# An eight-core matmul chain with LayerNorm: x tiles loaded ahead of W, W's masks on GpSimd, W's column sums inside the first F loop

### Which function is being tuned?

```
xn = layernorm(x)                                  # x: 2 x 4096 x 4096
attn = einsum('ds,td->st', w1, w2) * sparse_mask   # "A", 4096 x 4096
y = gelu(einsum('bds,st->bdt', xn, attn) + b2)
f = einsum('bsh,oh->bso', xn, W * mask)
out = x + y + f
```

### What does the change do?

Four things move. (1) x tiles 0 to 7 are all loaded behind the last piece of w1 and ahead of W; before, tiles 0 and 1 went between pieces 48 and 53 of w1, tiles 2 to 5 behind w1, and tiles 6 and 7 behind W. (2) The eight mask multiplies of W (128x2048 bf16 each) go from VectorE to GpSimd. (3) The 32 matmuls that sum W's columns go, each ahead of its chunk's six F matmuls, into another bank (that of unit 12, ps5), whose last reader must have gone. (4) The statistics of tiles 0 and 1 go from inside the A stage behind it, group products 1 and 2 change places, the first six sparse mask loads wait for six used w1 pieces, and the loads of b2 and diag stand behind all of the sparse mask.

```diff
@@ group_at
-            for g in range(1, NGR):
-                if (i, c) == ((6, 8), (9, 24), (13, 8))[g - 1] if g < 4 else (i, c) == (4 * g, 16):
+            for g in range(2, NGR):
+                if (i, c) == ((9, 16) if g == 2 else (13, 8) if g == 3 else (4 * g, 24)):
                     return g
@@ y_product
                 bank_free(y_unit(i))
+                if i == EARLY:
+                    t.wait_ge(sumw_ev, 1)
@@ w_sum
                 if c == 0:
-                    t.wait_ge(small_ev, 2)
-                m = t.matmul(ps[7][:, :], onesb[:, :], WmT32[:, c, :],
+                    bank_free(2 * EARLY)
+                m = t.matmul(unit_bank(2 * EARLY)[:, :], onesb[:, :], WmT32[:, c, :],
@@ first F loop
             for c in range(SC):
                 if c % 4 == 0:
                     t.wait_ge(w_mask, c // 4 + 1)
+                w_sum(c)
                 for i in range(EARLY):
...
-                if c >= LAG:
-                    w_sum(c - LAG)
-            for c in range(SC - LAG, SC):
-                w_sum(c)
+                if c == 24:
+                    group_product(1)
@@ VectorE
-                if b == 6:
-                    statistics(0)
-                    statistics(1)
-            statistics(2)
-            statistics(3)
+            for j in range(4):
+                statistics(j)
             group_first(0)
             statistics(4)
-            mask(0)
-            mask(1)
             statistics(5)
-            mask(2)
             group_second(0)
-            for q in range(3, NQ):
-                mask(q)
             statistics(6)
             statistics(7)
             group_first(1)
-            for i in range(4):
+            group_second(1)
+            for i in range(EARLY):
                 f_evacuate(i)
-            group_second(1)
-            f_evacuate(4)
-            f_evacuate(5)
+            y_evacuate(6)
             statistics(8)
-            y_evacuate(6)
-            statistics(9)
             f_evacuate(6)
             y_evacuate(7)
+            statistics(9)
+            f_evacuate(7)
             statistics(10)
-            f_evacuate(7)
             statistics(11)
@@ ScalarE
             square(0)
+            raw(0)
             square(1)
+            raw(1)
+            column_sums_a()
             square(2)
-            raw(0)
-            raw(1)
-            column_sums(csA, 0)
+            raw(2)
             square(3)
-            raw(2)
+            raw(3)
             square(4)
-            raw(3)
+            raw(4)
             square(5)
-            raw(4)
             raw(5)
+            square(6)
             root(0)
@@ GpSimd
+            def mask(q):
+                g_.wait_ge(W_ld[q % 3], 16 * (q // 3 + 1))
+                g_.wait_ge(fm_ld[q % 3], 16 * (q // 3 + 1))
+                w = WmT[:, q * 2048:(q + 1) * 2048]
+                g_.tensor_tensor(w, w, fms[:, (q % 3) * 2048:(q % 3 + 1) * 2048],
+                                 ALU.mult).then_inc(w_mask, 1)
...
             for n in range(16, 64):
                 w1_load(n)
-                if n == 48:
-                    x_load(0)
-                elif n == 52:
-                    x_load(1)
-            for j in range(2, 6):
+            x_load(0)
+            g_.dma_start(out=perm[:, :], in_=perm_in[:, :]).then_inc(c_ld[2], 16)
+            for j in range(1, XS):
                 x_load(j)
+            w_load(0)
+            w_load(1)
+            w_load(2)
             for q in range(NQ):
-                w_load(q)
-            x_load(6)
-            x_load(7)
+                mask(q)
+                if q + 3 < NQ:
+                    w_load(q + 3)
@@ SyncE
+            sy.wait_ge(w1_used, 6)
+            for k in range(SC):
+                mask_load(k)
             sy.dma_start(out=b2B[:, :], in_=b2_in[:, :]).then_inc(c_ld[0], 16)
             sy.dma_start(out=diag[:, :], in_=diag_in[:, :]).then_inc(c_ld[1], 16)
-            for k in range(SC):
-                mask_load(k)
```

More of the change, by code:

```diff
@@ L24 @@
 NGR = RC // 4
-LAG = 12
 UB = 7
@@ L99, in build_program @@
         unit_mm = sem("unit_mm")
+        sumw_mm = sem("sumw_mm")
         small_mm = sem("small_mm")
@@ L104, in build_program @@
         ones_set = sem("ones_set")
-        w_mask = sem("w_mask")
         x_sum = sem("x_sum")
@@ L118, in build_program @@
         y_raw = sem("y_raw")
+        sumw_ev = sem("sumw_ev")
         sd_set = sem("sd_set")
@@ L123, in build_program @@
         gelu_done = sem("gelu_done")
+        w_mask = sem("w_mask")
         u_a = sem("u_a")
@@ L139, in build_program @@
         fms = aux.ap().bitcast(BF16)
-        xsq_late = w1r.ap()[:, 8192:16384].bitcast(F32)
-        xsq_early = WmT.ap()[:, 0:8192].bitcast(F32)
+        xsq = w1r.ap()[:, 8192:16384].bitcast(F32)
         def xt(j):
@@ L154, in xc @@
             return xt(j).rearrange("p (h k l) -> p h k l", h=8, l=4)[:, c // 4, :, c % 4]
-        def xsq(j):
-            return xsq_early if j < 2 else xsq_late
         def x_count(j):
@@ L203, in group_small @@
         def group_small(g):
-            return 1 if g == 0 else 2 + g
+            return 1 + g
         def tensor_program(t):
@@ L243, in w_sum @@
                 if c == 0:
-                    t.wait_ge(small_ev, 2)
-                m = t.matmul(ps[7][:, :], onesb[:, :], WmT32[:, c, :],
+                    bank_free(2 * EARLY)
+                m = t.matmul(unit_bank(2 * EARLY)[:, :], onesb[:, :], WmT32[:, c, :],
                              start=(c == 0), stop=(c == SC - 1))
                 if c == SC - 1:
-                    m.then_inc(small_mm, 1)
+                    m.then_inc(sumw_mm, 1)
             def group_product(g):
@@ L336, in a_accumulate @@
                                     ALU.add).then_inc(acc_op, 1)
[L338 to L343, removed]
             def sums(src, dst, read):
@@ L351, in squares_sum @@
                 v.wait_ge(x_sq, j + 1)
-                sums(xsq(j), S[:, 512 + (j % 4) * 128:512 + (j % 4 + 1) * 128], xsq_read)
+                sums(xsq, S[:, 512 + (j % 4) * 128:512 + (j % 4 + 1) * 128], xsq_read)
             def x_sums(j):
@@ L498, in square @@
                 s.wait_ge(x_ld[j % XS], x_count(j))
-                if j == 2:
+                if j == 0:
                     s.wait_ge(a_mm, 32)
-                elif j >= 1:
+                else:
                     s.wait_ge(xsq_read, j)
-                s.activation(xsq(j), xt(j), AF.Square).then_inc(x_sq, 1)
+                s.activation(xsq, xt(j), AF.Square).then_inc(x_sq, 1)
             def raw(i):
@@ L534, in prepare_w @@
                 if i == 0:
-                    s.wait_ge(small_ev, 3)
+                    s.wait_ge(sumw_ev, 1)
                 if i >= 2:
@@ L546, in gelu, with column_sums_a, column_sums_w @@
                 s.activation(ybs(i), ybs(i), AF.Gelu, scale=sti(i, RSTD)).then_inc(gelu_done, 1)
-            def column_sums(dst, n):
-                s.wait_ge(small_mm, n + 1)
-                s.activation(dst[:, :], ps[7][:, :], AF.Identity).then_inc(small_ev, 1)
+            def column_sums_a():
+                s.wait_ge(small_mm, 1)
+                s.activation(csA[:, :], ps[7][:, :], AF.Identity).then_inc(small_ev, 1)
+            def column_sums_w():
+                s.wait_ge(sumw_mm, 1)
+                s.activation(csW[:, :], unit_bank(2 * EARLY)[:, :],
+                             AF.Identity).then_inc(sumw_ev, 1)
             square(0)
+            raw(0)
             square(1)
+            raw(1)
+            column_sums_a()
             square(2)
-            raw(0)
-            raw(1)
-            column_sums(csA, 0)
+            raw(2)
             square(3)
-            raw(2)
+            raw(3)
             square(4)
-            raw(3)
+            raw(4)
             square(5)
-            raw(4)
             raw(5)
+            square(6)
             root(0)
@@ L567, in scalar_program @@
             prepare(1)
-            square(6)
+            square(7)
+            root(1)
+            column_sums_w()
+            prepare_w(0)
+            prepare_w(1)
             gelu(0)
@@ L572, in scalar_program @@
             prepare(3)
-            square(7)
+            prepare_w(2)
+            prepare_w(3)
             gelu(2)
             gelu(3)
[L576 to L580, removed]
             prepare(4)
             prepare(5)
+            square(8)
             prepare_w(4)
@@ L586, in scalar_program @@
             gelu(5)
-            square(9)
             prepare(6)
             gelu(6)
-            square(10)
+            square(9)
             prepare(7)
             gelu(7)
+            square(10)
             square(11)
@@ L642, in w_load @@
             def w_load(q):
-                if q == 0:
-                    g_.wait_ge(xsq_read, 2)
                 if q < 3:
@@ L682, in gpsimd_program @@
                 w1_load(2 * q + 1)
-            g_.dma_start(out=perm[:, :], in_=perm_in[:, :]).then_inc(c_ld[2], 16)
```

(17 more changed lines are left out.)

### What does the profiler show before the change?

One profiled execution on the slowest core, in us unless ns is written; L12 is line 12 of the kernel. 1 busy time (PEld: TensorE's weight loads), 2 busy tenths in 40 slices (PEclk: granted clock), 3 DMA queues, 4 the chain that ended last, 5 costly groups with the idle time before them and its releaser, 6 DMA issues.

```text
span 1207.0 us, 14368 instructions; the slowest of 8 cores (1205.0 to 1207.0 us)
## 1 busy us (share of the span) xinstructions
PE 1133.7 (94%) x5170; PEld 569.7 (47%) x5170; DVE 761.9 (63%) x548; ACT 445.0 (37%) x376; POOL 330.4 (27%) x355
## 2 busy tenths in 40 slices
PE   3879999599998969988999999999999999999998
PEld 1334444245553535544555555555555555555554
DVE  0002122066938798797978787787979787877840
ACT  0000000112325636454463736445454637364431
POOL 2101111001035614143231514142332315141331
PEclk9989999899998989998999999999999999999999
DMA  9999999999597956483847466473838374664100
GB/s 173 173 166 197 188 186 186 181 180 160 125 198 144 165 154 112 99 156 69 163 87 154 79 130 115 96 147 63 161 76 160 75 156 82 129 116 93 44 18 27
DMA packets 45429, 156.46 MB, mean 130 GB/s; under 512 B 5296, under 2 KB 5296, under 8 KB 37168
## 3 DMA queue, kind: packets, MB, share of 16 engines
q0 software_dynamic: 22032, 113.29, 57.7%
q1 hardware_dynamic: 23328, 42.26, 10.8%
HBM read 245.74 MB, written 16.78 MB: 217 GB/s over the span
## 4 chain that ended last, share of the span: by engine, by line
PE 67%; DMA 12%; DVE 10%; issue 5%; ACT 3%; POOL 3%; DVEq 0%; POOLq 0%; ACTq 0%
PE ps L228 28%; PE ps L235 27%; PE ps L282 11%; DMA w1r<-w_in 11%; DVE S L347 7%; ACT w1r L503 2%; DMA w2T<-x_in 2%; POOL yb L663 1%; PE ps L267 1%; POOL aux L676 1%; DVE Tq L373 1%; DVE R L375 1%; DVE aux L435 0%; POOL aux L671 0%; DVE WmT L342 0%
## 5 line engine op out<-in xcount | busy, mean ns | idle before, releaser
L347 DVE TENSOR_REDUCE S<-w1r 128x128 f32<-128x4096 f32 x78 | 342.6, 4410 | 14.0 <-ACT w1r L503 14.0
L228 PE MATMUL ps<-Ab,w2T 128*128 128x512 bf16 x1024 | 226.1, 379 | 0.0
L235 PE MATMUL ps<-WmT,w2T 128*128 128x512 bf16 x960 | 214.7, 382 | 5.9 <-DVE aux L435 5.9
L282 PE MATMUL ps<-w2T,w1r 128*128 128x512 bf16 x832 | 187.6, 388 | 19.2 <-DMA w1r<-w_in 18.9
L228 PEld LDWEIGHTS ps<-Ab,w2T 128*128 128x128 bf16 x1024 | 115.9, 113 | 105.1
L326 DVE TENSOR_TENSOR Ab<-ps,aux 128x512 bf16<-128x512 f32 x32 | 20.1, 684 | 222.8 <-PE ps L282 217.7
L235 PEld LDWEIGHTS ps<-WmT,w2T 128*128 128x128 bf16 x960 | 108.4, 114 | 105.6 <-issue 9.0
L676 POOL TENSOR_TENSOR aux<-aux,yb 128x512 f32<-128x512 f32 x64 | 81.4, 1272 | 248.1 <-ACT yb L546 246.0
L663 POOL TENSOR_TENSOR yb<-yb,tb 128x512 f32<-128x512 f32 x64 | 81.3, 1271 | 247.2 <-ACT tb L528 245.9
L503 ACT ACTIVATE w1r<-w2T 128x4096 f32<-128x4096 bf16 x32 | 115.9, 3623 | 84.8 <-DVE S L347 64.6
L347 DVE TENSOR_REDUCE S<-w2T 128x128 f32<-128x4096 bf16 x32 | 141.2, 4412 | 0.0
(11 more groups left out here) (64 smaller groups left out, 862.3 us busy)
## 6 DMA issues: line engine op xcount, KB each, us to landing
w1r<-w_in POOLq DMA_DIRECT2D x64, 512.0 KB, 24.0
w2T<-x_in POOLq DMA_DIRECT2D x32, 1024.0 KB, 11.4
xi<-x_in POOLq DMA_DIRECT2D x16, 1024.0 KB, 13.5
w1r<-x_in POOLq DMA_DIRECT2D x16, 1024.0 KB, 11.6
aux<-xres_in SPq DMA_DIRECT2D x64, 256.0 KB, 6.7
out_t<-aux SPq DMA_DIRECT2D x64, 256.0 KB, 7.3
aux<-sm_in SPq DMA_DIRECT2D x32, 256.0 KB, 15.6
w2T<-w_in POOLq DMA_DIRECT2D x8, 512.0 KB, 31.7
```

Source lines behind the costliest of these rows:

```text
L228: m = t.matmul(unit_bank(y_unit(i))[:, :], xc(i, c), Ab32[:, c, :], start=(c == 0), stop=(c == SC - 1))
L235: m = t.matmul(unit_bank(f_unit(i))[:, :], xc(i, c), WmT32[:, c, :], start=(c == 0), stop=(c == SC - 1))
L282: i = t.matmul(ps[(b % 2) * 4 + j][:, :], w1s[:, n % 8, dd, j * 128:(j + 1) * 128], w2T32[:, d, :], start=(d == 0), stop=(d == SC - 1))
L347: v.tensor_reduce(dst, src.rearrange("p (h k l) -> p k h l", h=8, l=4), AX.XY, ALU.add).then_inc(read, 1)
```

### How long did it take before?

| what | value |
|---|---|
| median of 3 runs | 1211.08 us (1209.01 to 1258.91) |
| profiled execution, its own time | 1208.43 us |
| profiled execution, span of the slowest core (core 3) | 1207.0 us |
| TensorE busy | 1133.7 us, 94% of the span |
| VectorE busy | 761.9 us, 63% |
| ScalarE busy | 445.0 us, 37% |
| GpSimd busy | 330.4 us, 27% |
| written by DMA | 156.46 MB, mean 130 GB/s |

### Faster or slower?

New time over old: 1.011, so slower.

The changed kernel took 1222.95 us (1222.09 to 1223.58, 4 runs) beside 1210.05 us before; the ratio is 1.011, 95% interval 1.009 to 1.013. It is slower by 13 us, where 15 us less was forecast. In some executions two or more cores have a lower granted clock (0.96 or less, the others 0.97 to 0.99) and take longer, so kernels are compared by executions, or by cores, without it. The profiled execution took 1223.58 us, its slowest core (core 6) has a span of 1222.0 us. TensorE's waits that the profile names add up to 83.2 us (38.7 + 25.9 + 9.2 + 6.7 + 2.2 + 0.3 + 0.2), where they were 69.2 before (27.0 and 18.9 for w1, 17.4 and 5.9 of the earlier trace rows): 14 us more, and the span is 15 us longer.

What follows compares the result with a forecast made beforehand. TensorE was taken to bound the kernel wherever it is fed, so its idle time counts. Waits falling (-19 us) and the F loop ending later (+4) gave -15 us, so 1196 us, range 1183 to 1214.

Steps and rivals of the forecast that it cites:

- The A stage: A stage, 210 to 250 us: TensorE's 12.5 us idle shrinks without two x tiles; A ends about 11 us earlier.
- The wait for x tile 0: Start of the y products: tile 0, behind the last w1 piece, costs a wait of about 5 us.
- The y products: After A: x tiles of 5.5 us transfer keep ahead of 7 us products, which end about 6 us earlier.
- The first F loop: Begins 9 to 10 us after the y products, runs at TensorE's pace, ends about 4 us later than before.
- GpSimd's mask: First F loop: 5.1 us estimated per 2048-column mask, less than the 6.05 us of its group of 28 matmuls.
- The strongest way to a slower kernel: First F loop: 9 us masks set the pace, 72 us against 48, time 1220 us; no chance of its own given.
- The step that failed: Behind the F loop: TensorE's waits for group statistics (17.4 us) and a bank (5.9) fall from 23.3 to about 4.
- the two terms of the forecast sum: Whole kernel: -19 us from statistics and bank waits, +4 us from the first F loop's later end, together -15 us.

### Why was the prediction wrong?

Forecast were 1196 us, 15 less than before; measured were 1222.95 beside 1210.05 us, 13 more.

**The main cause.** TensorE waits 33.7 us, where it waited 9.2, for the statistics of tiles 8 to 11, in the middle of F product 9. VectorE makes them 16.3 us later than before, for two reasons of about equal weight. The first is VectorE's order: the change puts the evacuation of y 6 ahead of statistics 8 and that of F 7 ahead of statistics 10. VectorE works in program order and idles 32.4 and 7.2 us ahead of these two 0.7 us operations, with reductions of 4.4 us behind them, of which the first could have begun at 398.0 us, when the square of tile 8 was there, and began at 409.3. It is shown from both sides. With VectorE's order put back alone, the changed kernel's wait fell by 8.4 us (ratio to before 1.004 where it was 1.011). With that order put into the kernel before (ScalarE's squares 9 and 10 had to follow), its wait grew by 8.4 us and its time by 8.1. The second is that ScalarE and GpSimd are late: ScalarE waits for W's column sums, at the end of the F loop, before it prepares tiles 2 and 3, so GpSimd, in program order too, issues the loads of tiles 8 to 13 at 382.8 and no longer at 370.6 us, and its adds and the stores that free residual buffers follow late. ScalarE's square of tile 8, too, ends 5.5 us later than before. With these two prepares put ahead, alone, the wait fell by 9.5 us (ratio 1.0036). With both, and ScalarE's squares of tiles 9 and 10 as before, it fell by 18.4 us, and the kernel, its masks still on GpSimd and its loads in the new order, was faster than before (0.9965).

The Trainium skill, page "PSUM — Partial Sum Buffer", section "Engine vs sequencer instructions", says that the queues of ScalarE, VectorE and GpSimdE are strictly first in, first out. The trace agrees for VectorE: the square of tile 8 was there at 398.0 us, and no reduction of it passed the evacuation that waited until 408.7.

**The A stage: right in kind, too small.** Forecast was that the 12.5 us of idle time between 210 and 250 us go and that A ends some 11 us earlier. They fell to 1.6 us, and A ended at 265.7 us, 15.0 before its old end at 280.7. The forecast counted the idle time alone: the granted clock of these 40 us was 0.83 before and 1.00 in the change, and each of the two runs of matmuls behind a wait had cost some 1.5 us more than at full pace (64 matmuls took 15.5 us, later 14.0).

**The wait for x tile 0: right in kind, too large.** It was given 5 us and took 2.2. The y products ended 10.9 us earlier than before (312.1 and 323.0), where 6 were forecast.

**The first F loop: right in its wait, wrong in its place and length.** The loop was to begin 9 to 10 us after the y products, 4 us later than before, to run at TensorE's pace of 48.4 us (eight groups of 6.05), and to end 4 us later than before. It began 9.2 us after the y products, but at 321.3 us, 1.5 us earlier than before (322.8). It took 51.7 us, since its first matmuls behind the wait ran at half pace (the granted clock from 320 to 340 us was 0.83, before 1.00). y product 6, which follows it, began at 373.0 us (before: 371.2), 1.8 us later. That the end comes near the forecast is in part luck: two misses of 5.5 us earlier and 3.3 us longer work against each other. All of the 10.9 us that were won up to the end of the y products are given back here, where TensorE waits for W's first mask (done at 321.0 us) and for the raw y that frees the sums' bank (320.0).

**GpSimd's mask: right in kind, 1 us too large.** The mask was estimated at 5.1 us from a float32 add of 1271 ns for 512 columns and takes 4.1, less than the 6.05 us of its 28 matmuls. The strongest way to a slower kernel, as the prediction named it, was a mask of 9 us, for a slower multiply or for sharing with VectorE; the mask was not that slow. Small VectorE operations did stretch beside GpSimd's (last section), but VectorE was early there and still idled 7.2 us ahead of the first F evacuation. The kernel got slower by a way that the prediction doesn't have:

**The step that failed** is the forecast that TensorE's waits for the group statistics (17.4 us) and for a bank (5.9 us) fall from 23.3 us to about 4, argued from the 35 us of reductions that tiles 8 to 11 still need. The bank's 5.9 us went. The statistics' 17.4 us became 38.7: 9.2 became 33.7, and a later wait of 8.2 became 4.6. So the two terms of the forecast sum, -19 for these waits and +4 for the end of the F loop, were +15.4 and +1.8; the span grew by 15.0 us. The prediction counted VectorE's work, masks gone and 35 us of reductions left, and gave its gaps no term. The work was counted rightly (eight reductions of 4.4 us, 35 us), but from the first to the last of them VectorE took 45.5 us (42.2 before), and it began the first 13.0 us later than before. Each operation of the new order should have been given the time at which its inputs are there. y 6 needs a GpSimd add behind the adds of six other tiles. That add ended at 408.3 us in the kernel before, in whose trace it could be read, and VectorE reached that point at 376.3 us now. An engine with less to do had come early to a wait that a neighbour sets.

**Not tried:** the masks back on VectorE alone, and W ahead of x. What they cost or give by themselves stays open. The runs show only that with both of them in place, and the orders of VectorE and ScalarE mended, the loss is gone.

### What carries over to other kernels?

When a change reorders an engine that works in program order, write beside each moved operation when its last input arrives and from whom, and put what is ready (here 4.4 us reductions on a tile whose squares are made) ahead of what waits on another engine. Busy time saved on an engine is not won while the next thing in its queue waits for someone else: VectorE lost some 10 us of masks (eight of 1.2 us) ahead of this stretch and idled 32.4 us, the last 10.7 of them with work at hand behind the waiting operation. A wait for a result of a stage's end, put into an in-order engine, can also delay what other engines do with this one's later results, as ScalarE's wait for the column sums held back GpSimd's loads by 12.2 us.

### What did the runs show of the hardware that was not expected?

Some small VectorE operations lasted until a GpSimd operation beside them had ended. VectorE's timeline of the changed kernel, and GpSimd's below it:

```profile
328.65 0.25 DVE L387 TENSOR_TENSOR Pd<-ps,diag 128x96 f32<-128x96 f32 x1
329.00 0.25 DVE L395 TENSOR_REDUCE stt<-Pd 128x8 f32<-128x96 f32 x1
329.36 3.25 DVE L398 TENSOR_SCALAR stt<-stt 128x4 f32<-128x4 f32 x1
332.53 0.16 DVE L399 TENSOR_SCALAR stt<-stt 128x4 f32<-128x4 f32 x1
...
333.90 4.47 DVE L409 TENSOR_TENSOR stt<-stt 128x4 f32<-128x4 f32 x1
338.30 4.41 DVE L337 TENSOR_REDUCE S<-w1r 128x128 f32<-128x4096 f32 x1
```

```profile
328.48 4.10 POOL L645 TENSOR_TENSOR WmT<-WmT,aux 128x2048 bf16<-128x2048 bf16 x1
...
334.25 4.09 POOL L645 TENSOR_TENSOR WmT<-WmT,aux 128x2048 bf16<-128x2048 bf16 x1
```

L398 and L409, on 128x4 elements, mostly take 0.17 and 0.16 us. Here they took 3.25 and 4.47 us and ended with a mask multiply (332.6 and 338.3 to 338.4 us). The trace books it as busy. The two small operations ahead of L398 lay beside the same mask and took 0.25 us each; the one reads a PSUM tile and an SBUF tile, the other is a reduction. The 4.4 us reductions did not stretch (4.41 us beside masks and without). The Trainium skill, page "SBUF — State Buffer", section "SBUF: two separate sides", describes an exclusive lock on a port pair shared by VectorE and GpSimd, taken by whichever starts first and held for the whole instruction, for VectorE operations in a two-port mode or with two SBUF inputs. L409, with two SBUF inputs, and the untouched reductions agree with it. L398 has one input, and no run shows whether it was in a two-port mode; and by the trace's start times L409 began 0.35 us ahead of the mask with which it ended, so "whichever starts first" is not borne out by these times. GpSimd's adds of 1.27 us at 358 to 362 us did the same to three VectorE operations on 128x32 elements (two casts and a subtraction with two inputs, 0.18 to 0.19 us at other times, here 0.98 to 1.13), right ahead of group product 1, for which TensorE waited 0.4 us.

In these two cases a long wait slowed the matmuls behind it little more than a short one did. After the 33.7 us wait, the last 15 matmuls of F product 9 took 5.4 us (458.9 to 464.35), 2.2 us more than at 0.216 us each; the granted clock from 440 to 460 us, a window that is nearly all wait, was 0.50, the level of 1.2 GHz. After the 9.2 us wait of the kernel before, the last 7 took 3.0 us and the y product behind them some 0.5 us more than the usual 6.9, together 2.0 us more.
